# Layer of latent attention and experts: first rows, last sums and expert weights at other places

### What is the reference?

```python
x = x + attention(layernorm(x))      # 16 heads of 32, causal, keys and values through a latent of 128
x = x + ffn(layernorm(x))

# attention: k_lat = (x @ wk + bk) @ wkl + bkl, the same for v; q = x @ wq + bq
k = einsum('bsl,hld->bhsd', k_lat, upk_w) + upk_b
out = softmax(mask(q @ k.T / sqrt(32))) @ v ; out @ wo_w + wo_b

# ffn: 8 experts, top 2 of softmax(x @ gate_w.T), weights normalised to sum 1
routed = sum_e gates[:, e] * ((silu(x @ w_gate[e]) * (x @ w_up[e])) @ w_down[e])     # 352 wide
shared = (silu(x @ sw_gate) * (x @ sw_up)) @ sw_down
```

### What was edited?

There are four parts.

- The first 512 rows of x are requested first on the sync queue, before the weights, instead of on GpSimd's. The six bias loads move from the sync queue to ScalarE's.
- In the last attention unit key tile 11 is summed by ones on TensorE instead of by GpSimd.
- In the first chunk of the output stage the normalising, the high copy and the low part go by token tile of 128, the split of the output projection by slice of 128 rows, and TensorE waits for each token tile by itself.
- The second block's expert weights are requested before the second block's entries and before the last shared result is stored. They are split one tile earlier; those of a later block are split one tile later where the block before it has more than one tile.

```diff
@@ projections
             def _(sp):
-                with nc.allow_non_contiguous_dma(reason="bias columns"):
+                load_rows(sp.dma_start, x, 0, xin).then_inc(s_x0, 16)
+                with nc.allow_non_contiguous_dma(reason="weights by head"):
                     for n, name in enumerate(("wq_w", "wk_w", "wv_w")):
...
-                    for n, name in enumerate(("wq_b", "wk_b", "wv_b")):
-                        sp.dma_start(bcol[:, n], w[name].rearrange("(k p) -> p k", p=P)).then_inc(s_w, 16)
...
@@ ScalarE, ahead of its first copy
+                    for n, name in enumerate(("wq_b", "wk_b", "wv_b")):
+                        act.dma_start(bcol[:, n], w[name].rearrange("(k p) -> p k", p=P)).then_inc(s_w, 16)
...
@@ attention
+LAST_ONES = ONES_TILES[NQ - 1][:-2] + (11,) + ONES_TILES[NQ - 1][-2:]
...
+    ones_of = [ONES_TILES[q] for it, q in units[:-1]] + [LAST_ONES]
+    pool_of = [tuple(kt for kt in ORDER[q] if kt not in ones_of[u]) for u, (it, q) in enumerate(units)]
@@ output stage, sync
                 sp.wait_ge(s_map, 2)
+                sp.wait_ge(s_xst, NCH * 16)
+                fetch_expert(nc, sp, keep, w, 1, other, keep["weights_in"][1])
                 fetch_entries(nc, sp, keep, scratch, 1, keep["entries_in"][1])
                 store_acc(NCH - 1)
-                sp.wait_ge(s_xst, NCH * 16)
@@ output stage, ScalarE
-                act.activation(woh, wos[:], ACT.Copy).then_inc(s_wh, 1)
+                for k in range(KD):
+                    act.activation(woh[:, k], wos[:, k], ACT.Copy).then_inc(s_wh, 1)
...
-                o_high(0, first=True)
+                for t in range(TPC):
+                    act.wait_ge(s_on, rows_done(0, t + 1))
+                    act.activation(tile_of(oh, t), tile_of(on, t), ACT.Copy).then_inc(s_oh, 1)
                 act.activation(gwh, gw[:], ACT.Copy).then_inc(s_wh, 1)
@@ output stage, VectorE
-                v.tensor_tensor(on[:], oin[:], rin[:], ALU.mult).then_inc(s_on, 1)
-                v.wait_ge(s_wh, 1)
-                v.tensor_tensor(wol, wos[:], f32(woh), ALU.subtract).then_inc(s_wl, 1)
-                o_low(0, first=True)
-                v.wait_ge(s_wh, 5)
+                def first_rows(t):
+                    v.tensor_tensor(tile_of(on, t), tile_of(oin, t), tile_of(rin, t), ALU.mult).then_inc(s_on, 1)
+
+                def first_low(t):
+                    v.wait_ge(s_oh, rows_done(0, t + 1))
+                    v.tensor_tensor(tile_of(ol, t), tile_of(on, t), f32(tile_of(oh, t)), ALU.subtract).then_inc(s_ol, 1)
+
+                first_rows(0)
+                for k in range(KD):
+                    v.wait_ge(s_wh, k + 1)
+                    v.tensor_tensor(wol[:, k], wos[:, k], f32(woh[:, k]), ALU.subtract).then_inc(s_wl, 1)
+                first_low(0)
+                for t in range(1, TPC):
+                    first_rows(t)
+                for t in range(1, TPC):
+                    first_low(t)
+                v.wait_ge(s_wh, KD + 4)
                 v.tensor_tensor(gwl, gw[:], f32(gwh), ALU.subtract).then_inc(s_wl, 1)
@@ output stage, TensorE
                 def att(c, first=False):
-                    pe.wait_ge(s_ol, c + 1)
+                    if not first:
+                        pe.wait_ge(s_ol, rows_done(c))
                     for t in range(TPC):
+                        if first:
+                            pe.wait_ge(s_ol, rows_done(0, t + 1))
                         if t >= 2:
                             pe.wait_ge(s_x1, c * TPC + t - 1)
@@ experts
         for b in range(1, NB):
-            free = last_tile(b - 2) if b > 1 else 2
+            free = last_tile(b - 2) + (TILES[b - 1] > 1) if b > 1 else 1
             if not late and i == free:
                 out.append((b, 0))
@@
     def sync(sp):
-        fetch_expert(nc, sp, keep, w, 1, wt[1], s_w[1])
         sp.wait_ge(s_first, 16)
```

More of the change, by code:

```diff
@@ L183, in phase_project @@
         s_split = al.sem("a_weights_split")
-        s_x = al.sem("a_x_in")
+        s_x0, s_x = al.sem("a_first_x_in"), al.sem("a_x_in")
         s_xfree = al.sem("a_x_read")
@@ L210, in _ @@
                         sp.dma_start(lat[:, n], w[name].rearrange("(k p) n -> p k n", p=P)).then_inc(s_lat, 16)
-                    for n, name in enumerate(("wq_b", "wk_b", "wv_b")):
-                        sp.dma_start(bcol[:, n], w[name].rearrange("(k p) -> p k", p=P)).then_inc(s_w, 16)
-                    sp.dma_start(bcol[:, 3], w["upk_b"].rearrange("h d -> (h d)").rearrange("(k p) -> p k", p=P)).then_inc(s_w, 16)
-                    for n, name in enumerate(("wkl_b", "wvl_b")):
-                        sp.dma_start(bcol[:, 4, n:n + 1], w[name].rearrange("(p a) -> p a", a=1)).then_inc(s_w, 16)
                     for n, name in enumerate(("upk_w", "upv_w")):
@@ L254, in chunk @@
                         g.wait_ge(s_xfree, c)
-                    g.dma_start(xin[:], x[bass.ds(c * CH, CH), :].rearrange("(t p) n -> p t n", p=P)).then_inc(s_x, 16)
+                        g.dma_start(xin[:], x[bass.ds(c * CH, CH), :].rearrange("(t p) n -> p t n", p=P)).then_inc(s_x, 16)
                     if c == 5:
@@ L288, in high @@
                         act.activation(dst, ob[j % 4][:], ACT.Identity, bias=bias).then_inc(s_hi, 1)
+                with nc.allow_non_contiguous_dma(reason="bias columns"):
+                    for n, name in enumerate(("wq_b", "wk_b", "wv_b")):
+                        act.dma_start(bcol[:, n], w[name].rearrange("(k p) -> p k", p=P)).then_inc(s_w, 16)
+                    act.dma_start(bcol[:, 3], w["upk_b"].rearrange("h d -> (h d)").rearrange("(k p) -> p k", p=P)).then_inc(s_w, 16)
+                    for n, name in enumerate(("wkl_b", "wvl_b")):
+                        act.dma_start(bcol[:, 4, n:n + 1], w[name].rearrange("(p a) -> p a", a=1)).then_inc(s_w, 16)
                 act.wait_ge(s_wq, 16)
@@ L315, in stats @@
                 def stats(c):
-                    v.wait_ge(s_x, c * 16 + 16)
+                    if c == 0:
+                        v.wait_ge(s_x0, 16)
+                    else:
+                        v.wait_ge(s_x, c * 16)
                     for t in range(TPC):
@@ L625, in phase_attention @@
     for n, (u, q, kt, p) in enumerate(steps):
-        if kt in POOL_TILES[q]:
-            if kt != POOL_TILES[q][0]:
+        if kt in pool_of[u]:
+            if kt != pool_of[u][0]:
                 pool_ops.append(n)
@@ L630, in phase_attention @@
             one_ops.append(n)
-    summed = [u for u, (it, q) in enumerate(units) if POOL_TILES[q]]
+    summed = [u for u in range(NU) if pool_of[u]]
     def masked(n):
@@ L645, in pool_count @@
         u, q, kt, p = steps[n]
-        if kt == POOL_TILES[q][0]:
-            n += PAIRS * (ORDER[q].index(POOL_TILES[q][1]) - ORDER[q].index(POOL_TILES[q][0]))
+        if kt == pool_of[u][0]:
+            n += PAIRS * (ORDER[q].index(pool_of[u][1]) - ORDER[q].index(pool_of[u][0]))
         return pool_ops.index(n) + 1
@@ L742, in _ @@
                     so_far = out
-                    if kt == POOL_TILES[q][1]:
-                        so_far = pt[(n - PAIRS * (ORDER[q].index(kt) - ORDER[q].index(POOL_TILES[q][0]))) % NPB][:]
+                    if kt == pool_of[u][1]:
+                        so_far = pt[(n - PAIRS * (ORDER[q].index(kt) - ORDER[q].index(pool_of[u][0]))) % NPB][:]
                         if f >= 2:
@@ L921, in exps @@
                         act.wait_ge(s_pv, before // 2 + 1)
-                        if steps[before][2] in POOL_TILES[steps[before][1]]:
+                        if steps[before][2] in pool_of[steps[before][0]]:
                             act.wait_ge(s_add, pool_count(before))
@@ L1030, in count_ones @@
                     u, q, kt, _ = steps[2 * m]
-                    if kt in POOL_TILES[q]:
+                    if kt in pool_of[u]:
                         return
                     lo = max(kt - TPC * q, 0) * P
-                    begin = ONES_TILES[q][0]
+                    begin = ones_of[u][0]
                     if kt == begin and u:
@@ L1039, in count_ones @@
                                         pt[(2 * m + h // 2) % NPB][:, h % 2, lo:],
-                                        start=(kt == begin), stop=(kt == ORDER[q][-1] and not POOL_TILES[q]))
+                                        start=(kt == begin), stop=(kt == ORDER[q][-1] and not pool_of[u]))
                     ins.then_inc(s_one, 1)
@@ L1289, in phase_shared, with rows_done, tile_of @@
         NRC = 34
+        def rows_done(c, t=TPC):
+            return TPC + c if c else t
+        def tile_of(ap, t):
+            return ap[:, :, t * P:(t + 1) * P]
         with nc.Block() as block:
@@ L1296, in load @@
                 def load(c):
-                    sp.wait_ge(s_ol, c)
+                    sp.wait_ge(s_ol, rows_done(c - 1))
                     load_attention(sp.dma_start, scratch, c, ahead).then_inc(s_o, 16)
@@ L1349, in normalize @@
```

(20 more changed lines are left out.)

### What did one profiled run look like?

How to read it: one execution, slowest core, us unless ns; L and a number is a source line. 1 busy time by engine, 2 the same in 40 slices (tenths; PEclk the granted TensorE clock), 3 DMA queues, 4 the chain that set the end, 5 groups by cost and what they waited for, 6 DMA issues and landing times. The chain is left out here.

```text
span 2300.3 us, 32737 instructions
## 1 busy us (share of the span) xinstructions
PE 2139.7 (93%) x11865; PEld 1389.3 (60%) x11865; DVE 1483.7 (64%) x3323; ACT 1034.7 (45%) x1924; POOL 1168.6 (51%) x717
## 2 busy tenths in 40 slices
PE   6999899999999999999999988699998899999997
PEld 5777544444444444444444432577776798999896
DVE  3665786767767677777777760765657556565654
ACT  3333255555555555555555555322222334443433
POOL 1010166557465674656746557455563345465554
PEclk9999799999999999999999999899999899999999
DMA  5678711412213122161231200344432676767673
GB/s 169 233 264 257 194 31 38 93 33 69 67 38 93 29 67 72 38 153 29 68 71 38 73 17 19 124 147 129 147 111 80 235 242 196 237 227 249 215 225 115
DMA packets 172913, 283.69 MB, mean 123 GB/s; under 512 B 28622, under 2 KB 75214, under 8 KB 172752
## 3 DMA queue, kind: packets, MB, share of 16 engines
q1 hardware_dynamic: 151488, 219.09, 32.5%
q0 software_dynamic: 21264, 62.51, 8.2%
HBM read 196.22 MB, written 86.90 MB: 123 GB/s over the span
## 5 line engine op out<-in xcount | busy, mean ns | idle before, releaser
L931 ACT ACTIVATE b_pt<-b_st 128x512 f32<-128x512 f32 (+3 forms) x1280 | 612.5, 535 | 472.7 <-DVE b_st L893 187.6
L752 POOL TENSOR_TENSOR b_acc<-b_acc,b_pt 128x1024 f32<-128x1024 f32 (+1 forms) x256 | 592.9, 2346 | 214.3 <-ACT b_pt L931 213.7
L871 DVE TENSOR_REDUCE b_mpart<-b_mx 128x1 f32<-128x512 f32 x768 | 512.1, 686 | 184.8 <-PE b_mx L988 182.1
L1011 PE MATMUL b_st<-b_q,b_k 97*128 97x512 f32 (+2 forms) x1280 | 497.4, 402 | 57.5 <-ACT b_pt L931 54.0
L988 PE MATMUL b_mx<-b_k,b_q 96*128 96x512 f32 (+2 forms) x1280 | 508.9, 412 | 6.9 <-DVE b_mpart L871 3.3
L988 PEld LDWEIGHTS b_mx<-b_k,b_q 96*128 96x128 f32 x1280 | 248.4, 195 | 262.0 <-DVE b_mpart L871 148.9
L1011 PEld LDWEIGHTS b_st<-b_q,b_k 97*128 97x128 f32 x1280 | 242.3, 191 | 262.7 <-ACT b_pt L931 237.4
L1024 PE MATMUL b_ob<-b_pt,b_v 128*32 128x512 f32 (+3 forms) x2560 | 303.6, 547 | 1.1 <-ACT b_pt L931 1.1
L868 DVE CUSTOM_DVE_ANT_0 b_unread<-b_mx,b_later 128x384 bf16<-128x384 f32 (+3 forms) x512 | 244.5, 484 | 87.0 <-PE b_mx L988 86.3
L752 POOL TENSOR_TENSOR b_acc<-b_pt 128x1024 f32<-128x1024 f32 x48 | 113.5, 2379 | 263.0 <-ACT b_pt L931 263.0
L80 PE MATMUL c_fb<-e_w_split,e_xh 128*128 128x352 f32 x408 | 142.3, 349 | 1.4 <-DVE e_xl L1727 1.4
(11 more groups left out here) (296 smaller groups left out, 3818.0 us busy)
## 6 DMA issues: line engine op xcount, KB each, us to landing
b_q<-scr_qh SPq DMA_DIRECT2D x64, 256.0 KB, 4.5
b_k<-scr_kh SPq DMA_DIRECT2D x64, 256.0 KB, 4.1
sw_raw<-in_L_ffn_w_gate_dram SPq DMA_DIRECT2D x14, 704.0 KB
sw_raw<-in_L_ffn_w_up_dram SPq DMA_DIRECT2D x14, 704.0 KB
c_x_rows<-in_L_ffn_w_gate_dram SPq DMA_DIRECT2D x13, 704.0 KB
c_x_rows<-in_L_ffn_w_up_dram SPq DMA_DIRECT2D x13, 704.0 KB
a_xin<-in_L_attn_x_dram POOLq DMA_DIRECT2D x8, 1024.0 KB, 5.8
scr_qh<-wo SPq DMA_DIRECT2D x8, 1024.0 KB, 5.0
```

What stands on the lines that cost most here:

```text
L752: g.tensor_tensor(out[:, :, lo:], so_far[:, :, lo:], pt[n % NPB][:, :, lo:], ALU.add).then_inc(s_add, 1)
L871: v.tensor_reduce(part, mxb[i % NMX][:, 0:w], AX.X, ALU.max).then_inc(s_red, 1)
L931: act.activation(pt[n % NPB][:, j, lo:], stb[:, (2 * n + j) % NST, lo:], ACT.Exp, scale=SCALE).then_inc(s_exp, 1)
L1011: pe.matmul(stb[:, (2 * n + j) % NST, lo:], kb[:, h, at:at + P], qb[:, h, q * CH + lo:(q + 1) * CH], start=True, stop=True).then_inc(s_st, 1)
```

### What were the times without the change?

| | |
|---|---|
| runs | 2290.29, 2293.08, 2299.49 us, median 2293.08 |
| profiled execution | 2301.97 us, its span 2300.3 us |
| TensorE granted clock, mean | 0.974 |
| TensorE busy | 2139.7 us, 93% |
| VectorE, ScalarE, GpSimd busy | 64%, 45%, 51% |
| projections and attention | 0 to 1437.6 us |
| output rows, shared network, router | 1437.6 to 1783 us |
| experts | 1783 us to the end |

### What was expected?

TensorE, busy 93% of the span, was taken as the bound, so parts count by its idle or slow time. The terms 5 + 3 - 2 + 11 = 17 us gave 2276 us, range 2266 to 2287 us.

### Did it help?

Faster: a run takes 1.0% less time than it did.

The changed kernel takes 2271.11 us (median of 4 runs, 2270.15 to 2275.62) against 2295.89 us (2290.29 to 2299.49) for the kernel before in the same comparison. The ratio is 0.990, with a 95% interval from 0.9877 to 0.9924: 1.0% or about 25 us faster. The profiled executions are 2301.97 us before and 2270.15 us after, with spans of 2300.3 and 2268.3 us. Their 32.0 us are more than the medians differ by: the profiled execution of before is slower than all four of its timed runs, and that of after is its fastest. TensorE's busy time is 2128.6 us (94%), its mean granted clock 0.981.

A forecast was written before the change was run, and what follows sets the result against it.

The forecast's parts named there:

- The fourth block's stall: Expert stage: TensorE does 27 and 25 matmuls in two 10 us stretches where 64 fit; removing this gains about 11 us.
- Why that stall goes: Experts: fourth block's weights requested some 8 us sooner and wanted a tile (6.7 us) later, so the 10.00 us wait vanishes.
- the experts' term: Expert stage: about 11 us gained, from the wait for the fourth block's weights and the slow TensorE stretches behind it.
- the meeting of weight loads and row gathers: Experts: later collisions add or remove time within 2266 to 2287 us; if each block pays again, 2298 us.
- The start: Kernel start: x requested first, its statistics start near 6.7 us, TensorE's first product moves by about 5 us.
- fit behind the statistics: Kernel start: weights landing later and ScalarE's six bias loads issued first are both hidden behind the statistics of x.
- The end of attention: Last attention unit: TensorE idles 3.95 us for GpSimd's last sums; two adds leave GpSimd, four matmuls join TensorE: about 3 us less.
- The first output rows in pieces: Output stage: first row tile some 3 us sooner, but ScalarE reaches the shared weights about 2 us later: 2 us lost.

### Why was the prediction right, and where its sizes were off?

The change was forecast at 17 us and 2276 us, counted from 2293.08 us, and measured at 25 us and 2271.11 us, counted from 2295.89 us. Direction and range (2266 to 2287 us) held, the size of the gain was too small by 8 us. The main cause is the expert stage, and in it the later split of the weights. With that one edit alone the kernel took 2276.52 us where it took 2299.34 us before, and the expert stage fell from 517.2 to 499.2 us; with the whole change it is 498.7 us.

**The fourth block's stall, counted as 11 us: right.** TensorE's lost time at the sixth and seventh tile was 11.8 us in the kernel before and nothing after. With the fourth block's split alone made later these two tiles lost 0.5 us and the expert stage fell by 11.8 us, to 505.4 us.

**Why that stall goes: half right.** ScalarE waited 10.00 us for the fourth block's weights, and the prediction set against it 8 us from an earlier request and 6.7 us from the later split. In the changed kernel the request went out 6.3 us sooner by the stage's clock, but it landed only 3.6 us sooner, as it took 12.2 us instead of 9.5. The earlier request alone left a wait of 7.6 us and a stage of 514.2 us instead of 517.2, and its whole time was not clear of no change (5.7 us faster, interval from 0.7 us slower to 9.9 us faster). It isn't free either: the first expert row, gathered while those weights load, reached TensorE 4.9 to 6.1 us after its gather was issued in the four kernels with the early request, and 3.4 to 3.5 us after in the four without. That is 1.5 to 2.7 us, where the prediction allowed up to 1. So the early request about pays for itself, and the later split does the work.

**The step that failed: the experts' term as a whole, 11 us where it measured 18.5.** The prediction counted one stall, of the fourth block, and named the meeting of weight loads and row gathers only as a width of the range. In the kernel before, two neighbouring blocks' weights were requested 7.0 us apart (1910.61 and 1917.64 us) and the second met a gather of output rows issued at 1918.80 us. VectorE waited 5.97 us for those rows, and TensorE lost 2.7 and 2.3 us in two tiles, with 1.9 us more at one later tile. The later split moves the second request behind the gather. With the later split alone these stalls were gone; with it for the fourth block alone they were all there (3.4, 1.6 and 1.9 us). The two kernels differ in nothing else, so it is the later split of the other blocks that removes them. For the 19th tile all eight traces agree: it lost 1.8 to 3.4 us in the four kernels without that split and nothing in the four with it. The 1.9 us of the one later tile are less firm, as they were missing too in a kernel that left the expert part as it was before. How it does so is shown only in part. The chain that ends in the late rows (a scatter of output rows, the gather behind it, the sum) took 17.0 us with the fourth block's split alone later and 11.9 us with all of them later. Half of the difference lies in the gather, with a weight request 1.2 us before it; the other half lies in the scatter, at least 1.3 us of it ahead of that request, and its cause is open.

**The start, counted as 5 us: 4.3 us.** The first product moved by 5.2 us (23.65 to 18.43 us). The value bias, last of the queued loads, then held ScalarE 8.33 us until 25.88 us. That the loads after x "fit behind the statistics" held for wq and not for this one. Up to the store of the first attention unit the changed kernel gained 4.3 us in this pair of traces. How much the wait took back isn't shown, as this stretch took 287.3 to 290.7 us in five traces with the old start and 283.6 to 285.3 us in three with the new one. The prediction also had x land behind three weight matrices. It was two: the third was requested at 1.85 us and landed 12.9 us later, when x was already in.

**The end of attention, counted as 3 us: 4.2 us.** The idle time of 3.95 us at TensorE vanished, the additional matmuls with ones (eight in the trace, where the prediction wrote four) took 0.9 us, and the finishing matmuls became faster: eight took 1.04 us without a wait before them, at a granted clock of 1.00, and 1.94 us behind the wait, at 0.50. The last is the term that the sum had left out. The Trainium skill, "TensorE: Matmul & The Clock Gate", Part 1, says that the throttled state is the default and activity releases it. These rows agree: the low clock stands behind the idle 3.95 us.

**The first output rows in pieces, counted as a loss of 2 us: 0.5 to 1.6 us.** From the output stage's start to the first transposition of normalised rows the two kernels with pieces took 31.0 and 31.8 us, the six without 30.2 to 30.5 us. The mechanism was right. VectorE's split of the shared weights started 2.0 us later (10.3 us into the stage instead of 8.3), and TensorE, which had begun its first row tiles 3.0 us sooner, then waited 6.83 us for the residual instead of 3.09. Half of the delay came back elsewhere: the last two subtractions of that split took 1.81 us instead of 2.92 us, and GpSimd's four additions of the output bias took 5.06 us instead of 7.91. The excess lies in one addition, the fourth. Before, it started 1.2 us into VectorE's subtraction of 4.23 us and took 4.17 us, and the next subtraction was the slow one; after, it was started first and took 1.26 us. The kernel with whole rows and all else changed shows 4.17 and 2.92 us again. The additions, before, then after (shortest, median and longest in ns):

```profile
L1354 POOL TENSOR_TENSOR rin<-c_x_rows,wo_b x4: 1297/1306/4174, 1444.5 to 1448.3; 128x512 f32<-128x512 f32 x4
```

```profile
L1372 POOL TENSOR_TENSOR rin<-c_x_rows,wo_b x4: 1259/1303/1317, 1431.1 to 1434.9; 128x512 f32<-128x512 f32 x4
```

The Trainium skill, "SBUF — State Buffer", section "SBUF: two separate sides", says that GpSimd and VectorE lock a shared port pair against each other for a whole instruction where VectorE has two inputs in SBUF and GpSimd reads SBUF too. The trace agrees: the slow addition took 2.9 us longer than the others, and the subtraction that it met had 3.0 us left to run.

**What stays open.** Between the start and the last unit, where no instruction was changed, the attention stage took 1133.9 to 1139.8 us in five traces with the old start and 1131.0 to 1134.2 us in three with the new one. At the one place looked at, the executions differ by the length of a stretch at a lower clock. There one execution had 26 matmuls in 10 us at a granted clock of 0.57, another 39 at 0.83; an execution with the old start also had the short stretch. Here are the kernels before and after:

```profile
1337.00:1347.00 10.00, 8.32 (x26) 3.38 (x26) 6.54 (x12) 3.09 (x6) 4.72 (x2) 0.57 0.08 28
```

```profile
1330.00:1340.00 10.00, 8.40 (x39) 3.30 (x40) 6.87 (x14) 3.87 (x8) 4.72 (x2) 0.83 0.08 29
```

Whether the new start favours the short stretches, or eight traces happened to fall so, isn't settled; about 5 us hang on it. The three parts outside the experts measured 12.2 us together, with an interval of 5.5 to 16 us, where their own terms add up to about 8 us. The kernel before itself took 2291.43 to 2307.96 us in 21 runs, so differences of a few us between single traces carry little.

### What carries over to other kernels?

When an engine's program has a wait in the middle of its fixed order, ask first how late the thing waited for can be wanted. Here one tile later was worth 18 us of the expert stage, while asking for it earlier was worth 2 or 3 us of it and slowed the first rows. When several transfers start at fixed points of a loop, lay their times of request beside those of the short gathers that something waits for: here a large load that started about when a gather did made the gather 1.5 to 2.7 us longer for its consumer. An engine that begins sooner gains nothing if its second step waits for a chain that the early start has made longer.

### What did the runs show of the hardware?

- A gather of 128 rows of 2 KB took 3.4 to 3.5 us from issue to use without a weight load beside it, and 4.9 to 6.1 us with 2.1 MB of weights requested within half a microsecond of it.
- One addition on GpSimd (128 rows of 512, inputs in SBUF) took 4.17 us when it started 1.2 us into a VectorE subtraction of 4.23 us with two inputs in SBUF, and 1.26 to 1.32 us when it was first. The two VectorE subtractions behind it took 2.92 us and 1.81 us.
- Executions of identical instructions in the attention stage spread by 6 us (1133.9 to 1139.8 us), in a few steps of about 1.2 to 2.8 us; the one looked at goes with the granted clock (0.57 and 0.83 over 10 us).
